# The second up matrix's maximum behind the first's, and the output additions in two halves

**Profiler page.** One profiled execution on the slowest core, in us unless ns is written; L12 is line 12 of the kernel. 1 busy time (PEld: TensorE's weight loads), 2 busy tenths in 40 slices (PEclk: granted clock), 3 DMA queues, 4 the chain that ended last, 5 costly groups with the idle time before them and its releaser, 6 DMA issues.

```text
span 3062.3 us, 50504 instructions
## 1 busy us (share of the span) xinstructions
PE 2758.1 (90%) x19443; PEld 1522.3 (50%) x19443; DVE 2187.8 (71%) x3769; ACT 1603.7 (52%) x2605; POOL 1161.9 (38%) x892
## 2 busy tenths in 40 slices
PE   5999999999997999969969996996998799699998
PEld 3677767767776444424424442442443344244444
DVE  6666666676666777758858884885887688488777
ACT  2666666566565211435535553553555355355565
POOL 1777767767674377023123104112311410231000
PEclk8999999999999999989989997998999899799999
DMA  4334334344333000000000000000000000001001
GB/s 152 95 113 118 102 100 116 94 110 111 91 105 96 23 21 1 28 14 15 15 14 15 15 1 14 15 15 14 15 15 1 15 15 13 14 1 47 9 1 56
DMA packets 90238, 139.53 MB, mean 46 GB/s; under 512 B 6288, under 2 KB 52368, under 8 KB 89744
## 3 DMA queue, kind: packets, MB, share of 16 engines
q1 hardware_dynamic: 90000, 136.35, 15.0%
HBM read 94.38 MB, written 41.94 MB: 45 GB/s over the span
## 4 chain that ended last, share of the span: by engine, by line
PE 54%; DVE 4%; POOL 4%; issue 4%; ACT 1%; DVEq 0%; POOLq 0%; ACTq 0%
PE bank L85 14%; PE bank L87 14%; PE bank L86 14%; PE bank L1442 4%; PE bank L1443 4%; PE bank L1444 4%; DVE acc L1687 1%; POOL late L1916 1%; POOL odd_up L1916 1%; DVE mid L1839 1%; POOL w_f L1927 1%; DVE w_even L1839 0%; POOL odd_up L1915 0%; POOL w_even L1915 0%; DVE mid_lo L1847 0%
## 5 line engine op out<-in xcount | busy, mean ns | idle before, releaser
L1583 ACT ACTIVATE held<-bank 128x512 f32<-128x512 f32 x672 | 400.8, 596 | 666.8 <-DVE mid L1830 291.0
L1205 POOL TENSOR_TENSOR p_lo<-p,p_hi 128x1280 f16<-128x1280 f32 x128 | 342.1, 2673 | 200.5 <-ACT p_hi L1076 200.1
L1830 DVE TENSOR_TENSOR w_f<-bank,held 128x512 f32<-128x512 f32 x448 | 301.4, 685 | 64.3 <-PE bank L87 62.4
L1927 POOL TENSOR_SCALAR w_f<-w_f,w_alpha 128x512 f32<-128x512 f32 x84 | 70.5, 854 | 665.0 <-DVE w_alpha L195 665.0
L1594 ACT ACTIVATE w_f<-w_f,g_unscale 128x512 f32<-128x512 f32 x448 | 308.7, 714 | 15.2 <-DVE w_f L1830 8.0
L1830 DVE TENSOR_TENSOR mid<-bank,held 128x512 f32<-128x512 f32 x299 | 204.6, 690 | 141.5 <-PE bank L87 113.5
L85 PE MATMUL bank<-mid_hi,w_even 128*128 128x512 f16 x512 | 195.7, 382 | 89.7 <-DVE mid_lo L1847 88.8
L85 PE MATMUL bank<-mid_hi,odd_down 128*128 128x512 f16 x512 | 195.7, 382 | 88.1 <-DVE mid_lo L1847 88.1
L1069 ACT ACTIVATE p<-bank,logit_scale 128x384 f32<-128x384 f32 (+1 forms) x384 | 209.6, 618 | 102.7 <-PE bank L697 99.0
L843 DVE TENSOR_REDUCE row_max<-bank 128x1 f32<-128x128 f32 (+3 forms) x512 | 227.7, 484 | 36.3 <-PE bank L675 31.3
L1606 ACT ACTIVATE mid_hi<-mid 128x512 f16<-128x512 f32 x299 | 183.3, 625 | 121.1 <-DVE mid L1839 116.7
(11 more groups left out here) (308 smaller groups left out, 7345.6 us busy)
## 6 DMA issues: line engine op xcount, KB each, us to landing
rows<-qk_split SPq DMA_DIRECT2D x64, 512.0 KB, 3.6
w_even<-rows SPq DMA_DIRECT2D x128, 256.0 KB, 4.3
w_even<-rows SPq DMA_DIRECT2D x128, 128.0 KB, 2.7
w_f<-wg SPq DMA_DIRECT2D x8, 1024.0 KB, 4.9
w_f<-wu SPq DMA_DIRECT2D x8, 1024.0 KB, 5.0
w_f<-wd SPq DMA_DIRECT2D x8, 1024.0 KB, 5.5
late<-x SPq DMA_DIRECT2D x8, 512.0 KB, 6.2
x<-late SPq DMA_DIRECT2D x8, 512.0 KB, 3.8
```

Of the source, the lines that this page charges most:

```text
L1205: nc.gpsimd.tensor_tensor(p_lo[:, h % 2, :], p32[:, h % 2, :], p_hi[:, h % 2, :], ALU.subtract).then_inc(p_lo_done, 1)
L1583: nc.scalar.activation(held[:, 2 + i if k == 2 else i], x_bank[i][:], ACT.Copy).then_inc(x_held[i], 1)
L1830: nc.vector.tensor_tensor(to, side[:], held_of(c, i), ALU.add).then_inc(read, 1)
```

**Starting point.**

| what | before |
|---|---|
| median of 3 runs | 3063.84 us (3061.97 to 3064.49) |
| profiled execution, its span | 3064.06 us, 3062.3 us |
| TensorE (PE) busy | 2758.1 us, 90% of the span |
| VectorE (DVE) busy | 2187.8 us, 71% |
| ScalarE (ACT) busy | 1603.7 us, 52% |
| GpSimd (POOL) busy | 1161.9 us, 38% |

**Reference program.**

```python
mod = (_silu(L0_c) @ L0_wmod).reshape(L0_c.shape[0], 6, 1, -1)
...
h = _layernorm(x) * (1 + ca) + sa
x = x + ga * attn(h, wqkv, wo)
h = _layernorm(x) * (1 + cb) + sb
# ffn: tokens (4096, 256), Wg and Wu (8, 256, 1024), Wd (8, 1024, 256)
for wg, wu, wd in experts:
    acc = acc + (silu(h @ wg) * (h @ wu)) @ wd
x = x + gb * acc
```

**Patch.** For experts 2 to 7 GpSimd reduces the maxima of both up matrices before it scales and splits the first; for the down matrix and for expert 1 the order stays. `collect` takes one token half a, waits for that half's last down product (2a + 2 in place of 3 and 4), and stands twice in the round: behind `product` 21 and 22, and behind `low` 21. Before, both halves stood ahead of those products.

```diff
-                    def collect(q):
+                    def collect(q, a):
                         if q < 0 or q % QUADS != QUADS - 1:
                             return
                         e, tp, _ = place(q)
-                        for a in range(2):
-                            dve.wait_ge(down_done, 4 * q + (3 if a == 0 else 4))
-                            add_up(e % 2, 2 * tp + a, a)
+                        dve.wait_ge(down_done, 4 * q + 2 * a + 2)
+                        add_up(e % 2, 2 * tp + a, a)
...
                         add("21", UP, q)
                         add("22", UP, q)
-                        collect(q - 1)
                         product("21", q)
                         product("22", q)
+                        collect(q - 1, 0)
                         add("12", UP, q)
                         low("21", q)
+                        collect(q - 1, 1)
                         product("12", q)
                     low("12", NQ - 1)
                     low("22", NQ - 1)
-                    collect(NQ - 1)
+                    collect(NQ - 1, 0)
+                    collect(NQ - 1, 1)
...
+                    def reduce(e, i):
+                        reduce_amax(pool, 3 * e + i, spare[:])
+
                     def scaled(e, i):
                         n = 3 * e + i
                         slot, turn_no = stage_slot(e, i)
-                        reduce_amax(pool, n, spare[:])
                         pool.wait_ge(slot_in[slot], 16 * (turn_no + 1))
                         pool.wait_ge(alpha_done, n + 1)
...
+                    reduce(1, 0)
                     split_up(1, 0)
                     turn_tokens(0, four)
+                    reduce(1, 1)
                     split_up(1, 1)
                     turn_tokens(1, four)
+                    reduce(1, 2)
                     split_down(1)
...
                     for e in range(2, E):
+                        reduce(e, 0)
+                        reduce(e, 1)
                         split_up(e, 0)
                         split_up(e, 1)
+                        reduce(e, 2)
                         split_down(e)
```

**After the run.** Faster: a run takes 6.2% less time than it did.

The changed kernel takes 2873.01 us (2872.84 to 2876.30) against 3063.48 us for the kernel before in the same comparison: a ratio of 0.9381, 95% interval 0.9365 to 0.9397.

The account below looks back on a forecast made before the run. From about 1250 us TensorE was taken to bound the kernel; 175.9 us of waits, less perhaps 1 us, plus 14 us for the clock made 189 us together, predicting 2875 us, range 2866 to 2890.

Parts of the forecast that it names:

- The cause: Experts 2 to 7: VectorE stands still 30 us for the second up maximum, reduced after the first matrix's split; six TensorE waits vanish.
- The step from the wait to the end: TensorE from about 1250 us: its 175.9 us of waits for mid_lo, less perhaps 1 us, come off the time.
- The term for the clock: TensorE after each of six stalls: 7 us at mean clock 0.67 lose 2.3 us, 14 us in all.
- The room for the early reduction: GpSimd's second up maximum: input ready a round (about 14.2 us) earlier, against 7.51 + 0.40 us for the reduction.
- The output additions: Split output additions, about 0.69 us each, move in VectorE's order only; TensorE does not wait there; gain nothing.
- What was feared of the additions: Strongest opposing case: second maximum still late, later half of additions holds TensorE 1.4 us in 28 batches, 39 us: 3103 us.
- The split beside VectorE: Experts 2 to 7: GpSimd's split runs beside VectorE once the reduction moves ahead; no cost was set for it.

**Why the prediction was right.**

**The cause.** Six times, once for each of experts 2 to 7, VectorE stood still for 30.4 us in front of a maximum that GpSimd would reduce only after it had scaled and split another matrix, and TensorE behind it stood still for some 29 us. Reducing that maximum ahead of the split took the stalls away. With this reordering alone the kernel took 2873.56 us, against 2873.01 us with the whole change and 3063.58 us before. With the reduction left 9.4 us behind the point where VectorE needs it, the kernel took 2936.54 us. With GpSimd's order left as it was and VectorE asking for that maximum two rounds later, it took 2973.41 us. The cost is this wait.

**The step from the wait to the end.** The prediction took nearly every microsecond that TensorE waited for VectorE's low halves (mid_lo) as lost, since from 1250 us on it was busy 89.95 of 90.00 us outside the stalls. That held: TensorE's waits in this stage fell from 180.4 us (175.9 for mid_lo and 4.5 in small ones) to 7.2 us. It had put 174.9 of 175.9 us on the change; the idle time over the whole span fell by 175.2 us.

**The term for the clock.** It was put at 14 us, from 7 us at a mean clock of 0.67 behind one stall. TensorE's busy time fell by 15.9 us, and the clock behind those places is now 1.00. The idle time alone would have given 2888 us.

**The room for the early reduction.** The prediction set 7.9 us for the reduction against a round of 14.2 us. In the trace it took 6.8 us from its first instruction to its end, and 6.2 us were left before VectorE read it; VectorE waits nowhere for it from 1250 us on.

**The output additions.** The prediction gave the halving of the additions nothing. Alone it gave a ratio of 1.0005 (0.9995 to 1.0015). It moves small waits rather than removing them. With it TensorE waits 4.5 us in six waits for the additions, where the prediction had it wait for none; without it a few us for mid_lo and for ScalarE's copies stand there, and the time is the same. (The prediction's 0.69 us for one addition is its share of the chain; one takes 0.74 us.) What was feared of the additions, that they hold TensorE for 1.4 us in each of 28 batches, 39 us in all, did not come.

**The split beside VectorE.** The prediction took it for free that the split now runs while VectorE works. For TensorE it nearly is: at expert 2 it lost 1.23 us of 39.00 us beside the split of the first matrix, at experts 3 to 7 nothing. For the two engines it is not. The split grew from 21.9 to 26.7 us and VectorE was busy 36.14 of 39.00 us beside it; where an answer is needed at the end of the split, as with VectorE asking two rounds later, this growth costs time.

**The closeness of the sum.** The forecast, 2875 us, lies 2 us above the measured time. Its two terms came out as 175.2 us for the waits (forecast 174.9) and 15.9 us for the clock (forecast 14), but the clock term rests on one stall, and behind the six stalls the granted clock over as long a stretch lay between 0.53 and 0.79 on average. That it came so near is in part luck.

**What to carry to other kernels.**

An engine that works through its program in order makes whoever needs its short result wait for the long task in front of it; look for a short wait target (here 0.4 us of reduction, about 7 us with the gap ahead of it) released late by an engine with 38% busy time, and move the short task ahead of the long one as soon as its input is there. Moving the request later instead also helps, but it has to be sized by the long task's duration beside working engines: two rounds later still took 100 us more than the reordering. When a stall is removed, add the slow clock behind it to its price, here 2.3 to 2.7 us for each.

**What the runs showed of the hardware that was not expected.**

**GpSimd and VectorE slow each other.** These are lines of the kernel before, VectorE's for 1250 to 2800 us and GpSimd's for 1250 to 3000 us. Each stretch holds all of the preparation from expert 2 on; the changed kernel is further on at its end. Busy us and the mean ns of one stand behind the bar.

```profile
L1830 DVE TENSOR_TENSOR w_f<-bank,held 128x512 f32<-128x512 f32 x380 | 255.5, 685 | 52.9 <-PE bank L87 51.0 <-PE bank L1444 1.6
L1839 DVE SCALAR_TENSOR_TENSOR mid<-mid,mid_scale,w_f 128x512 f32<-128x512 f32 x254 | 206.0, 821 | 0.0
...
L1927 POOL TENSOR_SCALAR w_f<-w_f,w_alpha 128x512 f32<-128x512 f32 x72 | 62.3, 881 | 615.2 <-DVE w_alpha L195 615.2
```

The same three in the changed kernel:

```profile
L1830 DVE TENSOR_TENSOR w_f<-bank,held 128x512 f32<-128x512 f32 x434 | 291.3, 684 | 48.7 <-PE bank L87 48.7
L1839 DVE SCALAR_TENSOR_TENSOR mid<-mid,mid_scale,w_f 128x512 f32<-128x512 f32 x289 | 247.8, 868 | 0.0
...
L1930 POOL TENSOR_SCALAR w_f<-w_f,w_alpha 128x512 f32<-128x512 f32 x72 | 72.4, 1020 | 273.0 <-DVE w_alpha L195 265.4 <-issue 7.6
```

The mean of VectorE's product (L1839) rises from 821 to 868 ns and that of GpSimd's scaling from 881 to 1020 ns, though neither instruction changed. In the changed kernel single products beside the split of expert 2 take up to 1.75 us; in the 30 us ahead of it they take about 0.74 us. The Trainium skill's GPSIMD Engine Reference, in its Key points, says that GpSimd shares its SBUF interfaces with VectorE and contends with VectorE instructions that have two SBUF inputs; the product is one, and the trace agrees, with 47 ns on its mean. VectorE's addition (L1830), which reads one of its two inputs from a bank that TensorE writes, keeps its 685 ns (684 in the changed kernel).

**A gap stands ahead of every reduction.** In all six kernels each of the 21 reductions over partitions, most of them 0.4 us long, begins 5.7 to 7.9 us after the instruction ahead of it, without any instruction in between, and also where GpSimd had nothing else to do. The longest, 7.5 to 7.9 us, stand right behind a split. With the second reduction put between scaling and splitting a gap of 6.7 to 7.6 us stands behind it as well, six times, before the split begins. The GPSIMD Engine Reference of the Trainium skill, under Instruction dispatch, gives about 6 us with no visible profile instruction for the first call of a freshly loaded kernel. The size agrees (5.88 us). That it is loading here no run shows, nor whether the reduction itself works unseen in this time.

**On average the clock costs about the same behind short and long stalls.** TensorE's busy time above the changed kernel's was 15.9 us in the kernel before, with six stalls of about 29 us. It was 13.7 us with the reduction between scaling and splitting, six stalls of about 9 us, and 28.3 us with VectorE asking two rounds later, twelve of 2.5 to 7.3 us: 2.3 to 2.7 us for each. Twelve short stalls cost more of the clock than six long ones. Single ones differ: over the 7 us behind a stall the mean granted clock lay between 0.51 and 0.79, but behind one of the twelve, of 2.7 us, it stayed at 1.00.
